# Gated cross attention with experts: the row softmax spread by two K=1 products, hc formed on VectorE

**Trace summary.** How to read it: one execution, slowest core, us unless ns; L and a number is a source line. 1 busy time by engine, 2 the same in 40 slices (tenths; PEclk the granted TensorE clock), 3 DMA queues, 4 the chain that set the end, 5 groups by cost and what they waited for, 6 DMA issues and landing times.

```text
span 436.2 us, 7657 instructions
## 1 busy us (share of the span) xinstructions
PE 400.9 (92%) x2248; PEld 331.7 (76%) x2248; DVE 292.3 (67%) x965; ACT 214.7 (49%) x628; POOL 232.9 (53%) x311
## 2 busy tenths in 40 slices
PE   3697789989999989999999999999999979999976
PEld 1576578868888778788787888888878868888865
DVE  1556686686777673767867586677876584766544
ACT  2444555545555534555455555555555445553331
POOL 1312335555746545574754586574854466574763
PEclk9998999999999979999999999999999999999989
DMA  6953322333333221333232332333223322100000
GB/s 161 307 180 99 97 71 74 104 94 98 103 106 98 88 76 48 97 105 104 71 92 84 91 101 80 99 105 104 78 84 98 94 66 83 59 23 25 23 26 25
DMA packets 30361, 39.48 MB, mean 91 GB/s; under 512 B 4080, under 2 KB 26320, under 8 KB 30320
## 3 DMA queue, kind: packets, MB, share of 16 engines
q1 hardware_dynamic: 30320, 38.98, 29.8%
HBM read 31.63 MB, written 3.67 MB: 81 GB/s over the span
## 4 chain that ended last, share of the span: by engine, by line
PE 57%; DVE 25%; issue 7%; ACT 6%; POOL 3%; DMA 1%; SPq 1%; ACTq 0%; POOLq 0%; DVEq 0%
PE bank_m L355 28%; PE bank_q L355 6%; PE bank_s L389 6%; PE bank_q L422 4%; DVE x L650 3%; DVE wp L695 3%; PE bank_s L464 2%; PE bank_r L434 2%; PE bank_r L455 2%; PE bank_t L412 2%; PE bank_t L441 2%; ACT batt L500 2%; DVE nmax L627 2%; DVE h L640 2%; DVE f L671 1%
## 5 line engine op out<-in xcount | busy, mean ns | idle before, releaser
L481 ACT ACTIVATE o_act<-bank_m,w 128x256 f32<-128x256 f32 x162 | 67.4, 466 | 66.2 <-PE bank_m L355 66.1
L355 PE MATMUL bank_m<-wexp_hi,hT_hi 128*128 128x512 f32 x224 | 95.0, 424 | 0.0
L355 PE MATMUL bank_m<-wexp_hi,hT_lo 128*128 128x512 f32 x224 | 90.2, 402 | 0.0
L355 PE MATMUL bank_m<-wexp_lo,hT_hi 128*128 128x512 f32 x224 | 89.8, 401 | 0.0
L740 POOL TENSOR_TENSOR o_pair<-o_act 128x512 f32<-128x512 f32 x27 | 34.7, 1285 | 39.6 <-ACT o_act L481 39.3
L389 PE MATMUL bank_s<-cT,qT 128*112 128x375 f32 x128 | 49.2, 509 | 5.0 <-ACT qT L527 2.8
L430 PEld LDWEIGHTS bank_h<-aT,c_in 125*128 125x128 f32 x384 | 50.2, 200 | 2.9 <-ACT aT L496 0.8
L355 PEld LDWEIGHTS bank_m<-wexp_lo,hT_hi 128*128 128x128 f32 x224 | 43.1, 192 | 10.4
L430 PE MATMUL bank_h<-aT,c_in 125*128 125x112 f32 x384 | 50.0, 282 | 0.3 <-ACT aT L496 0.3
L731 POOL TENSOR_TENSOR hq_lo<-hq,hq_hi 128x224 fp32r<-128x224 f32 x32 | 23.6, 736 | 48.1 <-ACT hq_hi L511 48.1
L355 PEld LDWEIGHTS bank_m<-wexp_hi,hT_hi 128*128 128x128 f32 x224 | 43.3, 193 | 6.7
(11 more groups left out here) (92 smaller groups left out, 883.6 us busy)
## 6 DMA issues: line engine op xcount, KB each, us to landing
cT<-in_ctx_t SPq DMA_DIRECT2D x32, 375.0 KB, 3.2
c_in<-in_ctx SPq DMA_DIRECT2D x32, 375.0 KB
x_in<-in_x SPq DMA_DIRECT2D x32, 112.0 KB, 2.2
out_x<-xt SPq DMA_DIRECT2D x28, 128.0 KB, 3.2
wexp<-in_L_ffn_We SPq DMA_DIRECT2D x2, 1024.0 KB, 13.7
wqv<-in_L_xattn_W_qv SPq DMA_DIRECT2D x1, 1024.0 KB, 7.8
xt<-x SPq DMA_DIRECT2D x8, 112.0 KB, 2.2
xt<-x SPq DMA_DIRECT2D x8, 96.0 KB, 2.1
```

What stands on the lines that cost most here:

```text
L355: mm = pe.matmul(dst, lhs[a], rhs[b], start=first and n == 0, stop=last and n == 2)
L481: ins = act.activation(o_act[t % 2][:, 2 * (u - 1) + j, :], bank_m[n % 2][:, j * D:(j + 1) * D], ACT.Copy, scale=w8[:, t, 2 * u + j:2 * u ...
```

**Starting point.**

| what | value |
|---|---|
| median of three executions | 436.18 us |
| the profiled execution, its span | 438.32 us, 436.2 us |
| TensorE busy with matmuls | 400.9 us (92%), 2248 matmuls |
| VectorE, ScalarE, GpSimd busy | 292.3 us (67%), 214.7 us (49%), 232.9 us (53%) |
| chain that ended last, TensorE, VectorE, issue, ScalarE | 57%, 25%, 7%, 6% |
| granted TensorE clock over the span | 0.979 |
| L666, VectorE, multiply with accumulation, 112x256 | 406 ns, and 75 ns for reading the accumulator |
| L657, VectorE, reciprocal, 1x1 | 151 ns |
| L683, VectorE, copy of `hc` from PSUM, 128x2 | 153 ns |
| L511, ScalarE, cast of `hq_hi` from PSUM, 128x224 | 339 ns |

**Reference program.**

```python
def _xattn(encoder_hc, decoder_hq, w_sim, b_sim, W_qv, b_qv):      # [32,112,256], [32,375,256]
    Sim = (encoder_hc @ w1)[:, :, None] + (decoder_hq @ w2)[:, None, :] \
        + jnp.einsum('bid,bjd->bij', encoder_hc * w3, decoder_hq) + b_sim[0]
    A = jax.nn.softmax(Sim, axis=2)
    hq_hat = jnp.einsum('bij,bjd->bid', A, decoder_hq)
    Batt = jax.nn.softmax(jnp.max(Sim, axis=2), axis=1)
    hc_bar = jnp.einsum('bi,bid->bd', Batt, encoder_hc)[:, None, :]
    hc_hat = jnp.broadcast_to(hc_bar, encoder_hc.shape)
    feats = jnp.concatenate([encoder_hc, hq_hat, encoder_hc * hq_hat, encoder_hc * hc_hat], axis=-1)
    return feats @ W_qv + b_qv

def _ffn(x, Wg, We):                                                # 8 experts, the top 2 weighted
    gate = jax.nn.softmax(x @ Wg, axis=-1)
    top_val, top_idx = jax.lax.top_k(gate, 2)
    top_w = top_val / (top_val.sum(-1, keepdims=True) + 1e-9)
    x_experts = jnp.einsum('btd,edm->btem', x, We)
    return jnp.sum(jnp.take_along_axis(x_experts, top_idx[..., None], axis=2) * top_w[..., None], axis=2)

x = x + jnp.tanh(g_xattn[0]) * _xattn(_layernorm(x), ctx_1024, ...)
x = x + jnp.tanh(g_ffn[0]) * _ffn(_layernorm(x), Wg, We)
```

**Patch.**

`batt` is scaled on VectorE and split into two fp32r halves; two products with a row of ones (K=1) put their sum on all 128 partitions, and VectorE multiplies it with `eT` and accumulates along the row into `hc`. The column `batt_col`, its product and the product with `e` are gone. ScalarE no longer copies `bank_h` into `hq`: `f` and `hq_lo` are formed on VectorE from `bank_h` itself (`hq_lo` was on GpSimd), and `f_hi` moves from VectorE to ScalarE. The load of the expert weights, two transfers ahead of the loop, becomes eight of a quarter the size, issued in steps 0, 1 and 2.

```diff
+            def load_wexp(u):
+                for k in range(KD):
+                    sp.dma_start(wexp[:, k, 2 * u:2 * u + 2, :],
+                                 w_exp[2 * u:2 * u + 2, k * P:(k + 1) * P, :].rearrange("e q n -> q e n")).then_inc(s_wexp[u], 16)
...
-            for k in range(KD):
-                sp.dma_start(wexp[:, k, :, :], w_exp[:, k * P:(k + 1) * P, :].rearrange("e q n -> q e n")).then_inc(s_wexp, 16)
...
+                for u in {0: (0,), 1: (1,), 2: (2, 3)}.get(s, ()):
+                    load_wexp(u)
...
# tensor
-                    wait(pe, s_hq_hi, s)
+                    wait(pe, s_hq_lo, s)
...
-                    pe.wait_ge(s_batt_rinv, s + 1)
-                    pe.matmul(bank_r[0:L, M_COL:M_COL + 1], batt[0:1, :], batt_rinv[0:1, s:s + 1],
-                              start=True, stop=True).then_inc(s_col_mm, 1)
...
-                    pe.wait_ge(s_col, s + 1)
-                    for k in range(KD):
-                        mm = pe.matmul(bank_r[:, HC_COL + k:HC_COL + k + 1], e[s % 3][:, k * P:(k + 1) * P],
-                                       batt_col[:, s:s + 1], start=True, stop=True)
-                    mm.then_inc(s_hc_mm, 1)
+                    pe.wait_ge(s_batt_lo, s + 1)
+                    pe.matmul(bank_r[:, BB_COL:BB_COL + L], one_row[0:1, :], batt_hi[0:1, :], start=True, stop=False)
+                    pe.matmul(bank_r[:, BB_COL:BB_COL + L], one_row[0:1, :], batt_lo[0:1, :], start=False, stop=True).then_inc(s_bb, 1)
...
# scalar
-                    wait(act, s_f, s)
-                    wait(act, s_hq_lo, s)
-                    act.copy(hq[:, :, :], bank_h[:, 0:KD * L].rearrange("q (k l) -> q k l", k=KD)).then_inc(s_hq, 1)
-                    act.wait_ge(s_col_mm, s + 1)
-                    act.copy(batt_col[:, s:s + 1], bank_r[0:L, M_COL:M_COL + 1]).then_inc(s_col, 1)
...
+                if has(s):
+                    act.wait_ge(s_f, s + 1)
+                    wait(act, s_qv, s)
+                    act.copy(f_hi[:, :, :], f[:, :, :]).then_inc(s_f_hi, 1)
                 slot(s, 1)
...
# vector
+                    dve.wait_ge(s_batt_rinv, s + 1)
+                    wait(dve, s_bb, s)
+                    dve.tensor_scalar(batt_hi[0:1, :], batt[0:1, :], batt_rinv[0:1, s:s + 1], None,
+                                      ALU.mult).then_inc(s_batt_hi, 1)
+                    dve.wait_ge(s_batt_hi, s + 1)
+                    dve.scalar_tensor_tensor(out=batt_lo[0:1, :], in0=batt[0:1, :], scalar=batt_rinv[0:1, s:s + 1],
+                                             in1=batt_hi[0:1, :].bitcast(F32), op0=ALU.mult, op1=ALU.subtract).then_inc(s_batt_lo, 1)
                 slot(s, 0)
...
-                    dve.wait_ge(s_hq, s + 1)
+                    dve.wait_ge(s_hq_hi, s + 1)
                     wait(dve, s_f_lo, s)
-                    dve.tensor_tensor(f[:, :, :], eT[s % 2][:, :, :], hq[:, :, :], ALU.mult).then_inc(s_f, 1)
-                if has(s):
-                    dve.wait_ge(s_f, s + 1)
+                    hq = bank_h[:, 0:KD * L].rearrange("q (k l) -> q k l", k=KD)
+                    dve.tensor_tensor(f[:, :, :], eT[s % 2][:, :, :], hq, ALU.mult).then_inc(s_f, 1)
                     wait(dve, s_qv, s)
-                    dve.tensor_copy(f_hi[:, :, :], f[:, :, :]).then_inc(s_f_hi, 1)
+                    dve.tensor_tensor(hq_lo[:, :, :], hq, hq_hi[:, :, :].bitcast(F32), ALU.subtract).then_inc(s_hq_lo, 1)
...
-                    dve.wait_ge(s_hc_mm, s + 1)
-                    dve.tensor_copy(hc[:, s, :], bank_r[:, HC_COL:HC_COL + KD]).then_inc(s_hc, 1)
+                    dve.wait_ge(s_bb, s + 1)
+                    for k in range(KD):
+                        ins = dve.tensor_tensor_reduce(hc_junk[:, k, :], eT[s % 2][:, k, :], bank_r[:, BB_COL:BB_COL + L], 1.0, 0.0,
+                                                       ALU.mult, ALU.add, hc[:, s, k:k + 1])
+                    ins.then_inc(s_hc, 1)
...
# gpsimd
-                if has(s):
-                    pool.wait_ge(s_hq_hi, s + 1)
-                    pool.wait_ge(s_hq, s + 1)
-                    low(hq_lo[:, :, :], hq[:, :, :], hq_hi[:, :, :], s_hq_lo)
```

More of the change, by code:

```diff
@@ L139, in gated_cross_attention_moe @@
         batt_rinv = sb("batt_rinv", [1, B])
-        batt_col = sb("batt_col", [L, B])
+        batt_hi = sb("batt_hi", [1, L], F32R)
+        batt_lo = sb("batt_lo", [1, L], F32R)
+        one_row = sb("one_row", [1, P], F32R)
+        hc_junk = sb("hc_junk", [P, KD, L])
         hc = sb("hc", [P, B, KD])
-        hq = sb("hq", [P, KD, L])
         hq_hi = sb("hq_hi", [P, KD, L], F32R)
@@ L185, in gated_cross_attention_moe @@
         bank_m = [bank("bank_m0"), bank("bank_m1")]
-        M_COL, HC_COL = 128, 136
+        BB_COL = 128
         s_small = sem("s_small")
@@ L190, in gated_cross_attention_moe @@
         s_wqv = sem("s_wqv")
-        s_wexp = sem("s_wexp")
+        s_wexp = [sem(f"s_wexp{u}") for u in range(UNITS)]
         s_x = [sem(f"s_xin{p}") for p in range(4)]
@@ L197, in gated_cross_attention_moe @@
         s_ident = sem("s_ident")
+        s_one = sem("s_one")
         s_half = sem("s_half")
@@ L227, in gated_cross_attention_moe @@
         s_batt_rinv = sem("s_batt_rinv")
-        s_col_mm = sem("s_col_mm")
-        s_col = sem("s_col")
-        s_hc_mm = sem("s_hc_mm")
+        s_batt_hi = sem("s_batt_hi")
+        s_batt_lo = sem("s_batt_lo")
+        s_bb = sem("s_bb")
         s_hc = sem("s_hc")
         s_av = sem("s_av")
-        s_hq = sem("s_hq")
         s_hq_hi = sem("s_hq_hi")
@@ L379, in _ @@
             pe.wait_ge(s_ident, 1)
+            pe.wait_ge(s_one, 1)
             for s in STEPS:
@@ L498, in _ @@
                     act.wait_ge(s_m_nmax, s + 1)
-                    wait(act, s_col_mm, s)
+                    wait(act, s_batt_lo, s)
                     act.activation(batt[0:1, :], bank_r[0:1, 0:L], ACT.Exp, bias=m_nmax[0:1, s:s + 1],
@@ L538, in _ @@
                     act.wait_ge(s_shift1, b // 2 + 1)
-                    wait(act, s_hc_mm, b - 2)
+                    wait(act, s_eT_tr, b - 2)
                     wait(act, s_s1, b - 2)
@@ L548, in _ @@
                 for u in wexp_splits.get(s, ()):
-                    act.wait_ge(s_wexp, 16 * KD)
+                    act.wait_ge(s_wexp[u], 16 * KD)
                     act.copy(wexp_hi[:, :, u * UW:(u + 1) * UW], unit_weights(u)).then_inc(s_wexp_hi, 1)
@@ L553, in _ @@
         def _(dve):
+            dve.memset(one_row[:, :].bitcast(F32), 1.0).then_inc(s_one, 1)
             def slot(s, place):
```

**After the run.** The edit saved 2.6% of the run time.

| | before | after |
|---|---|---|
| median, on the same chip | 434.79 us (4 runs) | 424.04 us (4 runs, 421.35 to 425.41) |
| ratio, 95% interval | | 0.9739 [0.9686, 0.9792] |
| span of the profiled execution | 436.2 us | 421.4 us |
| TensorE busy with matmuls | 400.9 us | 387.4 us |
| VectorE, ScalarE, GpSimd busy | 292.3, 214.7, 232.9 us | 304.7, 211.1, 211.8 us |

What follows compares the result with a forecast made beforehand. TensorE was taken to set the pace in mid span. 27 us leaving its stream plus 3 us of waiting, less 10 us for new products, left 20; less 5 us of waits, plus 1 us from transfers, net 16: 420 us, range 411 to 430.

Steps and rivals of the forecast that it cites:

- What bounds the kernel: Mid span: TensorE, 92% busy, sets the pace, so what leaves its stream shortens a step unless another engine arrives last.
- What leaves the stream: TensorE: column product (0.28 us) and four passes over `e` (0.57 us) leave each step, 27 us over 32 batches.
- The wait for `batt_rinv`: TensorE ahead of the column product: 6.2 us of waiting, of which 3 us were counted as gained.
- What the new products cost: TensorE: two K=1 products of 112 columns add 0.3 us a step for both, 10 us in all.
- VectorE breaks even: VectorE: losing `f_hi`, the `hc` copy and half of `f` about offsets new one-partition and accumulating operations and `hq_lo`.
- What comes back as waits: Earlier TensorE waits for `f_lo` in perhaps a quarter of the steps, elsewhere for softmax rows; 5 us taken off.
- The early transfers: First steps: smaller early transfers of the expert weights give perhaps 1 us.
- The slower case: Longer VectorE chain ahead of `max` and `wp` ends each step last, 0.5 us more; some 442 us; over 1% slower 0.05.

**Why the prediction was right, and where its sizes were off.**

**The cause of the outcome.** The kernel went from 434.8 to 424.0 us because TensorE, which sets the pace, has a shorter stream in each step: 12.15 us became 11.67 us in mid span. A wait of 0.44 us for `batt_rinv`, the column product of 0.28 us and four passes over `e` of 0.56 us left it; two one-row products of 0.36 us and 0.36 us more ahead of them came. With only this part of the change, the K=1 products and the new `hc`, undone, the kernel took 436.7 us, as long as before (435.75 us on that chip). It is needed but not enough: with this part alone the kernel took 430.6 us, mostly because GpSimd's `f_lo` then came too late for the earlier TensorE (3.2 us of waits against 0.4). Forming `f` from PSUM and casting `f_hi` on ScalarE brought that kernel to 424.4 us. The whole change took 421.5 us when it ran again.

**What bounds the kernel: right.** The prediction took TensorE's stream for the pace in mid span. The kernel with its old TensorE stream, but VectorE busy for only 271.4 us and GpSimd for 207.1 us, took as long as before; each kernel whose stream was shortened was faster.

**What leaves the stream: right.** For the column product and the four passes over `e` 0.28 and 0.57 us a step were said, 0.280 and 0.563 us were found.

**The wait for `batt_rinv`: too small.** 3 us of the 6.2 us in the view of waits were counted. The distance between weight loads has it at 0.44 us a step, about 14 us over 32 batches. The view of waits counts a matmul's wait from the modelled end of the last matmul and misses most of it. The weight loads in the same view come near the 14 us:

```profile
PEld bank_r L434 <- DVE batt_rinv L657: 13.2, 30, 1.7
...
PE bank_r L434 <- DVE batt_rinv L657: 6.2, 9, 1.5
```

Where two products stand on either side of a wait, the distance between starts, compared with the same stretch without the wait, is the better number. The kernel after gave that stretch: 1.43 us for `bank_h` in place of 1.87. That part of the wait would stay was right: the new products waited for `batt_lo` in five steps, 4.1 us in all for their loads.

**What the new products cost: too small, by as much.** 0.3 us a step was said, from the 0.09 to 0.19 us that small products take. The products themselves take 0.36 us, but TensorE also stands still ahead of them, so that together they cost 0.72 us a step, 23 us over 32 batches and not 10. Of that 0.06 us a step is a single late `batt_lo`, and some 0.33 us the gap ahead of the first product. With the same data on 128 partitions instead of one, the stretch from the last load of the expert unit to the load behind the products fell from 0.92 to 0.58 us and the kernel took 417.9 us against 421.5 us on the same chip. The pair of one-row products between products of 128 rows thus costs TensorE 0.34 us more than a pair with 128 rows. The Trainium skill, "TensorEngine Tiling (Array Packing)", section "Tiling Modes", lists tilings with 32 rows beside those with 128 and says that "changing tiling mode (not just tile) drains the TensorE"; by that rule a one-row product that is run as a 32-row tile empties the array. The trace agrees: the first one-row load is 0.33 us later than the pitch of 0.23 us, and is on the pitch with K=128. That the one-row product is run as such a tile, and that the array is emptied, is not shown by any row.

**VectorE breaks even: not quite, and it didn't matter.** It was said to lose `f_hi`, the `hc` copy and half of `f`, and to gain about as much; the terms given add up to 1.50 us gained against 1.10 lost, which is 0.40 us more a step, and 0.39 us was measured. `f` fell by 428 ns, as said. `batt_hi` and `batt_lo` took 0.61 us and not 0.4, and `wp` grew by 83 ns on each of its 64 instructions, 5.3 us in all. VectorE was busy 304.7 us after 292.3, but TensorE seldom waited for it: the listed waits for `batt_lo` are 2.4 us in five steps, where those for `batt_rinv` had been 6.2 us.

The half of `f`'s 804 ns was put down to GpSimd. Before, `f` ran beside GpSimd's sum, as the timeline shows:

```profile
223.55 1.28 POOL L740 TENSOR_TENSOR o_pair<-o_act 128x512 f32<-128x512 f32 x1 [4.95 <-ACT o_act L481]
...
223.73 1.35 DVE L671 TENSOR_TENSOR f<-eT,hq 128x224 f32<-128x224 f32 x1 [0.46 <-ACT hq L507]
```

The sum ended at 224.83 and `f` 0.25 us later. So it was in 23 of the 32 steps: `f` took 0.80 to 1.36 us and ended 0.24 or 0.25 us behind the GpSimd operation that had begun before it. In the other nine it took 391 to 393 ns. The Trainium skill, "SBUF — State Buffer", section "SBUF: two separate sides", says that a VectorE operation with two SBUF inputs and a GpSimd operation that reads SBUF hold a shared port pair one after the other. The trace agrees here, with these 23 steps and with 376 ns once one input comes from PSUM. But the contention follows the timing: with the K=1 products and the new `hc` alone, `f` still read both inputs from SBUF and took 392 ns, while `f_hi` rose from 541 to 660 ns, `wp` from 752 to 818 ns and GpSimd's sums of 128x512 from 1285 to 1439 ns.

**What comes back as waits: the size about right, the place not.** 5 us were taken off, for waits for `f_lo` in a quarter of the steps and for softmax rows elsewhere. In mid span the products into `bank_q` grew by 0.033 us a step, 1 us over 32 batches, and TensorE's listed waits for `f_lo` are 0.4 us. The reason given, that GpSimd's sums ahead of `f_lo` aren't touched, leaves out `hq_lo`, which stood between them and left GpSimd. With `hq_lo` and VectorE's work left as they were, the kernel lost 0.2 us a step in just that place. But the other waits listed for TensorE's matmuls, without those for `batt_rinv` and `batt_lo`, rose from 23.8 to 28.2 us (26.7 when the kernel ran again). Most of that is the softmax rows, and most of theirs lies in the first 62 us:

```profile
PE bank_t L412 <- ACT a_norm L493: 9.3, 6, 2.7
```

```profile
PE bank_t L420 <- ACT a_norm L496: 12.9, 7, 3.6
```

There the changed kernel gained next to nothing: its first five steps took 63.0 us, and 59.3 us when it ran again, after 59.8 before.

**The early transfers: nothing.** 1 us was said for the smaller transfers of the expert weights. The first `a_norm` began at 13.45 us after and 13.08 us before, and the split load, added to the K=1 products and the new `hc` alone, left the kernel at 430.2 us after 430.6.

**The slower case** needed VectorE to end each step last. It grew by 0.39 us a step, near the 0.5 us feared, but it mostly had slack: in 14 of 15 mid-span steps `batt_lo` was ready 0.6 to 1.1 us early.

In sum, the forecast of 420 us, 16 us of gain, stood against 10.8 us in the medians (2.6%, and 2.9% when the kernel ran again; 14.8 us between the spans of the first two profiled executions, of which the clock has at most 3.2 by estimate). The mechanism was right: a shorter TensorE stream. Two terms were mis-sized, the wait for `batt_rinv` (3 us said, 14 found) and the new products (10 said, 23 found). That these errors of 11 and 13 us cancel was luck, and the number is near for that reason too.

**What to carry to other kernels.**

Where TensorE sets the pace, count a small product by the distance between the starts of the products around it, and not by its own rows: two K=1 products among full ones took 0.36 us themselves, and the gap ahead of them took another 0.33 us. Padding them to 128 partitions with zeros costs memory and took the gap away. When an engine is made earlier, list what it takes from the others and how late each of that is; relief of VectorE and GpSimd that is worth nothing by itself (436.7 us) was worth 9 us once TensorE was faster (430.6 to 421.5 us).

**What the runs showed of the hardware that was not expected.**

- One-row products between 128-row products: 0.92 us for two, from the last weight load ahead of them to the first behind them, against 0.58 us with the same products on 128 rows.
- The view of waits names the gap ahead of them "issue", 9.4 us in 26 steps; in the step shown it is 0.37 us, though the operand had been ready for 1.07 us. In the kernel before, the one-row column product waited for `batt_rinv` in 30 of 32 steps, which hid any such gap; whether one lay beneath was not tried.
- VectorE operations on one partition aren't cheap: 271 ns and 340 ns for 112 elements each, against 376 ns for 224 elements on 128 partitions.
- GpSimd's sum of 128x512 took 1.3 us each of 27 times before. With the K=1 products and the new `hc` alone it took 1.8 or 1.9 us in six of 27, in the step looked at beside VectorE operations with two SBUF inputs, the first of which had begun 0.01 us ahead of it. That these lengthened it fits `f` before, which waited for the sum; it wasn't tested alone.
